# Graph network of four layers: three VectorE results of the first layer kept in PSUM tiles

## The chip, the cores and the metric

The kernel runs on one core of a Trainium2 chip. The time is device time in microseconds (us) of one execution; the figure of a kernel is the median of its runs. Five engines work side by side, each on its own queue and in order: TensorE (PE, matrix products and transposes, output to PSUM), VectorE (DVE), ScalarE (ACT), GpSimd (POOL, here the issuer of gathers) and SyncE (SP, the issuer of the other transfers). They meet through semaphores.

## The reference

Four message-passing layers over a graph of 6250 nodes and 100000 edges sorted by destination, 128 features, each followed by a residual sum and a layer norm. The change touches the first layer alone:

```python
bf = jnp.exp(-gamma * (dist[:, None] - muk) ** 2)
bf = _ssp(bf @ W1 + b1)          # _ssp(x) = softplus(x) - log 2
bf = _ssp(bf @ W2 + b2)
cut = _smooth_cutoff(dist)[:, None]
msg = h[src] * edge_feat * bf * cut
node_h = jax.ops.segment_prod(msg, dst, num_segments=N)
return _ssp(node_h @ W3 + b3)
```

The stage at hand computes `msg` and the running product of `msg` along the edges of one destination, from which a later stage picks the last edge of each node.

## The kernel before

`program` runs the stages one after the other, with a barrier between them. The first layer's edge stage is `filter_products`. Features lie on the 128 partitions and edges along the free dimension. The 100352 padded edges go in 98 groups of GE = 1024 edges, eight tiles of 128. `over_groups` has every engine loop over the same step numbers, and in step s `s.ago(k)` is group s − k, so the stages of a group are spread over several steps. Within a step each engine takes its work in the order of the code.

One group passes through these operations:

- SyncE loads the distances, broadcast to all partitions (`dist`, L499), the source indices (`idx`, L501), the edge features (`ef`, L506) and a mask that is 0 where a new destination begins and 1 elsewhere (`keep`, L507); five steps later it stores the result (L511).
- GpSimd gathers the source rows, eight indirect DMAs of 128 rows into `G` (`gather_group`, L433).
- ScalarE makes the radial basis (L538, L541).
- TensorE makes the first product into z1 (psA, L572). Each product is two halves of 512 columns.
- ScalarE and VectorE make the softplus: `softplus_parts` (L455, L457, L459) writes parts1, and L639 takes the maximum of it and z1 + b1 into `sp1`.
- The same once more: second product into z2 (psB, L578), `softplus_parts` into parts2, and L613 writes `sp2`.
- L618 subtracts log 2 and multiplies by the edge features into `prod`.
- L628 scales the gathered rows by the cutoff into `Gc`. TensorE turns `Gc`, eight transposes of 128 × 128, into gt (psD, L591), as edges have to lie along the free dimension.
- L622 multiplies `prod` and gt into `D`; L634 makes `D0` = D × keep, L642 `D1` = D − D0, and the scan L647 computes run[i] = D0[i] × run[i − 1] + D1[i], started with the last column of the scan before.
- TensorE turns `run` back (psC, L584), and ScalarE copies it out (L555).

PSUM holds four tiles of 128 × 1024 fp32, each used once: psA = z1, psB = z2, psC = back, psD = gt. In SBUF `sp2`, `prod`, `Gc`, `D`, `D0`, `D1`, `parts1` and `parts2` are single; `rbf`, `sp1`, `G`, `ef`, `keep`, `run` have two buffers.

The order of work is written out by hand. In step s VectorE does L613, L618 and L622 for group s − 3, L628 for s − 2, L634 for s − 3, L639 for s − 1, and L642 and the scan L647 for s − 3. In step s TensorE does the first product for s − 1, the second for s − 2, the turning back for s − 4 and the turning of the gathered rows for s − 2. In step s ScalarE does L538 and L541 for s, the softplus of z1 for s − 1, that of z2 for s − 2 and the copy for s − 4.

Semaphores count these: `sp2_ok` (L613), `prod_ok` (L618), `D_ok` (three a group: L622, L634, L642), `run_ok` (L647), `turned` (L591), `scaled` (L628), `z1_ok`, `z2_ok`, `sp1_ok`, `parts1_ok`, `parts2_ok`. Before the change the second product waits for `sp2_ok` (L576), the turning of group n for `D_ok` at 3n − 2, which is L622 of group n − 1 (L589), and L613 for `prod_ok` of the group before (L612). The first product waits for `rbf_ok` and for `sp1_ok` of the group before (L569, L570).

Of the kernel before, what the change touches and what calls it, by code (L numbers as in the profile page):

```python
# [18 lines left out]
ALU = mybir.AluOpType  # L19
# [5 lines left out]
P = 128  # L25
# [3 lines left out]
GE = GT * P  # L29
# [19 lines left out]
LN2 = float(np.log(2.0))  # L49
# [30 lines left out]
def over_groups(eng, body, lag):  # L80

    for i in range(2 * PAIRS0):
        body(Step(i // 2, i % 2))
    with eng.Fori(PAIRS0, NG // 2) as pair:
        body(Step(pair, 0))
        body(Step(pair, 1))
    for i in range(NG, NG + lag):
        body(Step(i // 2, i % 2))


def wait_pos(eng, sem, count):

    if not (isinstance(count, int) and count <= 0):
        eng.wait_ge(sem, count)
# [32 lines left out]
def bcast(ap, axis, n):  # L127

    shape = list(ap.shape)
    shape.insert(axis, n)  # L130
    return ap.unsqueeze(axis).broadcast_to(shape)


def psum_half(ps, h):
    return ps[:, 512 * h:512 * h + 512]
# [326 lines left out]
def filter_products(nc, g, d):  # L462

    with ExitStack() as c:
        sb = lambda n, s, t=F32: c.enter_context(nc.sbuf_tensor(n, s, t))
# [4 lines left out]
        b1, b2, mu, neg_mu, lift1, lift2, clamp = (sb(x, [P, 1]) for x in ("b1", "b2", "mu", "neg_mu", "lift1", "lift2", "clamp0"))  # L470
        dist, idx, ef, G = two("dist", [P, GE]), two("idx", [P, GT], I32), two("ef", [P, GE]), two("G", [P, GE])
        sq, rbf, parts1, sp1 = sb("sq", [P, GE]), two("rbf", [P, GE]), sb("parts1", [P, GE]), two("sp1_", [P, GE])
        parts2, sp2, prod = sb("parts2", [P, GE]), sb("sp2", [P, GE]), sb("prod", [P, GE])
        keep = two("keep", [P, GE], BF16)
        Gc, D, D0, D1 = (sb(x, [P, GE]) for x in ("Gc", "D", "D0", "D1"))
        run, rows = two("run", [P, GE]), two("rows_sb", [P, GE])
        weights, vec = sem("weights"), sem("vec")
        dist_in, idx_in, ef_in, G_in, stored = (two_sems(x) for x in ("dist_in", "idx_in", "ef_in", "G_in", "stored"))
# [2 lines left out]
        scaled, sp2_ok, prod_ok, turned, D_ok, run_ok, back_ok, rows_ok = (  # L481
            sem(x) for x in ("scaled", "sp2_ok", "prod_ok", "turned", "D_ok", "run_ok", "back_ok", "rows_ok"))
# [3 lines left out]
        z1, z2, back, gt = g.psA, g.psB, g.psC, g.psD  # L486
        at = {}

        with nc.Block() as block:
# [69 lines left out]
            @block.tensor  # L559
            def _(eng):  # L560

                eng.wait_ge(weights, 80)
                eng.wait_ge(vec, 1)
                eng.matmul(shift, w2[:, :], ones_col[:, :], start=True, stop=True).then_inc(shift_ok, 1)
                eng.wait_ge(vec, 5)

                def step(s):
                    if (t := s.ago(1)) is not None:
                        eng.wait_ge(rbf_ok, t.n + 1)  # L569
                        wait_pos(eng, sp1_ok, t.n)  # L570
                        for h in range(2):
                            ins = eng.matmul(psum_half(z1, h), w1[:, :], rbf[t.slot][:, 512 * h:512 * h + 512], start=True, stop=True)  # L572
                        ins.then_inc(z1_ok, 1)
                    if (t := s.ago(2)) is not None:
                        eng.wait_ge(sp1_ok, t.n + 1)
                        wait_pos(eng, sp2_ok, t.n)  # L576
                        for h in range(2):
                            ins = eng.matmul(psum_half(z2, h), w2[:, :], sp1[t.slot][:, 512 * h:512 * h + 512], start=True, stop=True)  # L578
                        ins.then_inc(z2_ok, 1)
                    if (t := s.ago(4)) is not None:  # L580
                        eng.wait_ge(run_ok, t.n + 1)
                        wait_pos(eng, rows_ok, t.n)
                        for k in range(GT):
                            ins = eng.transpose(back[:, P * k:P * k + P], run[t.slot][:, P * k:P * k + P], g.ident[:, :])  # L584
                        ins.then_inc(back_ok, 1)
                    if (t := s.ago(2)) is not None:

                        eng.wait_ge(scaled, t.n + 1)
                        wait_pos(eng, D_ok, 3 * t.n - 2)  # L589
                        for k in range(GT):  # L590
                            ins = eng.transpose(gt[:, P * k:P * k + P], Gc[:, P * k:P * k + P], g.ident[:, :])  # L591
                        ins.then_inc(turned, 1)
                over_groups(eng, step, 4)

            @block.vector
            def _(eng):
                eng.memset(zeros[:, :], 0.0).then_inc(zero_ok, 1)
                eng.wait_ge(weights, 80)
                eng.memset(ones_col[:, :], 1.0).then_inc(vec, 1)
                eng.memset(clamp[:, :], CLAMP).then_inc(vec, 1)  # L600
                eng.tensor_scalar(neg_mu[:, :], mu[:, :], -1.0, None, ALU.mult).then_inc(vec, 1)
                eng.tensor_scalar(lift1[:, :], b1[:, :], -1.0, CLAMP, ALU.mult, ALU.add).then_inc(vec, 1)

                eng.wait_ge(shift_ok, 1)
                eng.scalar_tensor_tensor(b2[:, :], shift, -LN2, b2[:, :], ALU.mult, ALU.add).then_inc(b2_ok, 1)
                eng.wait_ge(b2_ok, 1)
                eng.tensor_scalar(lift2[:, :], b2[:, :], -1.0, CLAMP, ALU.mult, ALU.add).then_inc(vec, 1)

                def step(s):
                    if (t := s.ago(3)) is not None:  # L610
                        eng.wait_ge(parts2_ok, 3 * t.n + 3)
                        wait_pos(eng, prod_ok, t.n)  # L612
                        eng.scalar_tensor_tensor(sp2[:, :], z2[:, :], b2[:, 0:1], parts2[:, :], ALU.add, ALU.max).then_inc(sp2_ok, 1)  # L613

                        eng.wait_ge(sp2_ok, t.n + 1)
                        eng.wait_ge(ef_in[t.slot], 16 * (t.pair + 1))
                        wait_pos(eng, D_ok, 3 * t.n)
                        eng.scalar_tensor_tensor(prod[:, :], sp2[:, :], -LN2, ef[t.slot][:, :], ALU.add, ALU.mult).then_inc(prod_ok, 1)  # L618

                        eng.wait_ge(prod_ok, t.n + 1)  # L620
                        eng.wait_ge(turned, t.n + 1)
                        eng.tensor_tensor(D[:, :], prod[:, :], gt[:, :], ALU.mult).then_inc(D_ok, 1)  # L622
                    if (t := s.ago(2)) is not None:

                        eng.wait_ge(G_in[t.slot], 16 * GT * (t.pair + 1))
                        wait_pos(eng, turned, t.n)
                        tiles = lambda m: m.rearrange("p (k f) -> p k f", k=GT)
                        eng.tensor_tensor(tiles(Gc[:, :]), tiles(G[t.slot][:, :]), bcast(g.cut[:, bass.ds(t.n * GT, GT)], 2, F),  # L628
                                          ALU.mult).then_inc(scaled, 1)
                    if (t := s.ago(3)) is not None:  # L630
                        eng.wait_ge(D_ok, 3 * t.n + 1)
                        eng.wait_ge(keep_in[t.slot], 16 * (t.pair + 1))
                        wait_pos(eng, run_ok, t.n)
                        eng.tensor_tensor(D0[:, :], D[:, :], keep[t.slot][:, :], ALU.mult).then_inc(D_ok, 1)  # L634
                    if (t := s.ago(1)) is not None:

                        eng.wait_ge(parts1_ok, 3 * t.n + 3)
                        wait_pos(eng, z2_ok, t.n - 1)
                        eng.scalar_tensor_tensor(sp1[t.slot][:, :], z1[:, :], b1[:, 0:1], parts1[:, :], ALU.add, ALU.max).then_inc(sp1_ok, 1)  # L639
                    if (t := s.ago(3)) is not None:  # L640
                        eng.wait_ge(D_ok, 3 * t.n + 2)
                        eng.tensor_tensor(D1[:, :], D[:, :], D0[:, :], ALU.subtract).then_inc(D_ok, 1)  # L642

                        eng.wait_ge(D_ok, 3 * t.n + 3)
                        wait_pos(eng, back_ok, t.n - 1)
                        initial = 1.0 if isinstance(t.n, int) and t.n == 0 else run[1 - t.slot][:, GE - 1:GE]
                        eng.tensor_tensor_scan(run[t.slot][:, :], D0[:, :], D1[:, :], initial, ALU.mult, ALU.add).then_inc(run_ok, 1)  # L647
                over_groups(eng, step, 3)


# [963 lines left out]
def program(nc, d):  # L1614
    with ExitStack() as c:
# [12 lines left out]
        setup(nc, g, d)  # L1628
        scan_masks(nc, g, d)
        filter_products(nc, g, d)  # L1630
        g.recv = sb("recv", [P, RW])
        node_stage(nc, g, d, 0)
# [75 lines left out]
```

## Time and profile before

| | |
|---|---|
| median of 3 runs | 7014.16 us (7007.3 to 7023.95) |
| the profiled execution | 7018.46 us, span 7016.7 us |
| TensorE matmul, busy | 4274.3 us (61%) |
| TensorE weight load, busy | 3438.2 us (49%) |
| VectorE, busy | 3919.0 us (56%) |
| ScalarE, busy | 3000.3 us (43%) |
| GpSimd, busy | 4624.6 us (66%) |
| granted TensorE clock, mean | 0.727 |
| stage `filter_products` | about 340 to 1572 us |

Busy time is a sum over all stages, which have different limits; for the change the stage's own rows count. An idle time in brackets in a timeline is the engine's wait just before the instruction, and behind the arrow stands what ended it. The granted clock is 1.00 at TensorE's 2.4 GHz and 0.50 at 1.2 GHz.

### The profile page before, as it was taken

The page shows a single profiled execution, that of the slowest core. Times are in us where ns is not written, and L with a number is a line of the kernel's source. Part 1 is how long each engine was busy: PE and PEld are TensorE (multiplying, and loading weights), DVE is VectorE, ACT ScalarE, POOL GpSimd, SP SyncE. Part 2 cuts the span into 40 slices and gives each one's busy share as a digit, 9 for nine tenths or more (in the row PEclk, how much of TensorE's full clock was granted, in tenths as well). Part 3 has the DMA queues.
Part 4 walks back from the last instruction along what each step waited for, and adds up shares of the span by engine and source line. Part 5 has one row for each costly group of instructions (what it writes and reads, how often), then busy time and mean ns, then how long its engine had stood idle before and what let it go on. Part 6 is the DMA issues. An engine that isn't in the chain of part 4 may idle for free. (4 is left out here: it accounts for less than half of the span.)

```text
span 7016.7 us, 92835 instructions
## 1 busy us (share of the span) xinstructions
PE 4274.3 (61%) x22399; PEld 3438.2 (49%) x22400; DVE 3919.0 (56%) x6495; ACT 3000.3 (43%) x4664; POOL 4624.6 (66%) x3785
## 2 busy tenths in 40 slices
PE   5166666656888888883366666633545666663353
PEld 3133333324666666663256666633545666662352
DVE  9288888884555555553231111135554777776555
ACT  5187777762444444441100000005942555552693
POOL 8577777765588888886337777733535777772355
PEclk5587777875888888886555555557977888886897
DMA  0366666651455555555215555533523666662442
GB/s 9 86 196 194 190 189 189 188 174 36 91 91 95 94 90 95 94 90 99 59 44 131 131 130 129 131 84 105 143 73 105 172 175 173 173 177 84 117 143 70
DMA packets 951605, 848.89 MB, mean 121 GB/s; under 512 B 130040, under 2 KB 803856, under 8 KB 951546
## 3 DMA queue, kind: packets, MB, share of 16 engines
q1 hardware_dynamic: 712634, 582.58, 27.9%
q0 software_dynamic: 199136, 226.81, 18.0%
q10 hardware_dynamic: 39776, 38.80, 1.8%
q8 instruction: 27, 0.44, 0.0%
q14 instruction: 32, 0.26, 0.0%
HBM read 609.37 MB, written 238.50 MB: 121 GB/s over the span
## 5 line engine op out<-in xcount | busy, mean ns | idle before, releaser
L1054 POOL DMA_INDIRECT sums<-fs_total_a,fs_to_a x392 | 616.5, 1573 | 231.1 <-ACT fs_total_a L1071 112.1
L1054 POOL DMA_INDIRECT sums<-fs_total_b,fs_to_b x392 | 619.3, 1580 | 119.4 <-issue 98.0
L433 POOL DMA_INDIRECT G_a<-in_x,idx_a x392 | 480.3, 1225 | 188.4 <-issue 129.8
L433 POOL DMA_INDIRECT G_b<-in_x,idx_b x392 | 476.8, 1216 | 124.1 <-issue 124.1
L1584 POOL TENSOR_TENSOR ws_msg_a<-ws_V_a,scores 128x1024 f32<-128x1024 f32 x98 | 187.4, 1912 | 513.1 <-DMA ws_V_a<-rows 319.5
L433 POOL DMA_INDIRECT ea_G_a<-table,ea_idx_a x392 | 411.9, 1051 | 141.1 <-issue 130.1
L433 POOL DMA_INDIRECT as_G_a<-table_heads,as_idx_a x392 | 375.4, 958 | 139.0 <-issue 117.9
L433 POOL DMA_INDIRECT ea_G_b<-table,ea_idx_b x392 | 377.1, 962 | 119.5 <-issue 119.5
L433 POOL DMA_INDIRECT as_G_b<-table_heads,as_idx_b x392 | 374.1, 954 | 119.5 <-issue 118.9
L1243 PE MATMUL psA<-ed,as_hotT_a 128*128 x1568 | 342.2, 355 | 174.9 <-DVE as_e L1256 152.6
L1501 ACT COPY sm_stage<-psA 112x896 f32<-112x896 f32 x2 | 1.8, 905 | 1043.8 <-PE psA L1481 1043.8
L1243 PE MATMUL psA<-ed,as_hotT_b 128*128 x1568 | 342.2, 355 | 158.9 <-DVE as_e L1256 158.9
L1243 PEld LDWEIGHTS psA<-ed,as_hotT_a 128*128 128x128 f32 x1568 | 338.2, 332 | 179.0 <-issue 179.0
L1243 PEld LDWEIGHTS psA<-ed,as_hotT_b 128*128 128x128 f32 x1568 | 338.2, 332 | 163.0 <-issue 163.0
L1016 DVE TENSOR_TENSOR fs_away<-fs_away,fs_first 128x8 f32<-128x8 f32 x98 | 16.4, 167 | 595.1 <-DMA sums<-fs_total_b,fs_to_b 303.1
L1556 PE MATMUL psA<-ws_hot_a,ws_msg_a 128*128 128x128 f32 x1568 | 203.9, 284 | 200.1 <-DVE ws_acc_b L1607 154.2
L1325 PE MATMUL psA<-ea_we,ea_ef_a 128*128 128x128 f32 x784 | 175.1, 414 | 244.2 <-DMA ea_ef_a<-in_ef 244.2
L1556 PE MATMUL psB<-ws_hot_b,ws_msg_b 128*128 128x128 f32 x1568 | 201.6, 282 | 150.1 <-DVE ws_acc_b L1607 74.7
L1556 PEld LDWEIGHTS psA<-ws_hot_a,ws_msg_a 128*128 128x128 f32 x1568 | 185.7, 195 | 218.3 <-DVE ws_acc_b L1607 171.2
L1584 POOL TENSOR_TENSOR ws_msg_b<-ws_V_b,scores 128x1024 f32<-128x1024 f32 x98 | 187.3, 1912 | 159.2 <-PE psB L1556 158.1
L1325 PEld LDWEIGHTS psA<-ea_we,ea_ef_a 128*128 128x128 f32 x784 | 161.8, 315 | 253.3 <-issue 241.5
L1556 PEld LDWEIGHTS psB<-ws_hot_b,ws_msg_b 128*128 128x128 f32 x1568 | 183.7, 193 | 168.1 <-DVE ws_acc_b L1607 83.4
(414 smaller groups left out, 13094.8 us busy)
## 6 DMA issues: line engine op xcount, KB each, us to landing
ws_V_a<-rows SPq DMA_DIRECT2D x98, 512.0 KB
ws_V_b<-rows SPq DMA_DIRECT2D x98, 512.0 KB
dist_a<-in_ew SPq DMA_DIRECT2D x49, 512.0 KB, 6.0
dist_b<-in_ew SPq DMA_DIRECT2D x49, 512.0 KB
ef_a<-in_ef SPq DMA_DIRECT2D x49, 512.0 KB
ef_b<-in_ef SPq DMA_DIRECT2D x49, 512.0 KB
rows<-rows_sb_a SPq DMA_DIRECT2D x49, 512.0 KB
rows<-rows_sb_b SPq DMA_DIRECT2D x49, 512.0 KB, 5.6
```

What stands on the lines that cost most here:

```text
L433: pool.indirect_dma_start(rows[t.slot][:, k * width:(k + 1) * width], None, table, bass.IndirectOffsetOnAxis(ap=idx[t.slot][:, k:k + 1], a ...
L1016: eng.tensor_tensor(away[:, :], away[:, :], first[:, :], ALU.mult).then_inc(first_ok, 1)
L1054: pool.indirect_dma_start(d["sums"][k % NA], bass.IndirectOffsetOnAxis(ap=to[t.slot][:, k:k + 1], axis=0), total[t.slot][:, P * k:P * k + ...
L1243: ins = eng.matmul(dst_s[:, HEADS * k:HEADS * k + HEADS], hotT[t.slot][:, b, P * k:P * k + P], g.ed[:, :, :].rearrange("p b h -> p (b h)") ...
L1325: ins = eng.matmul(proj[u.slot][:, P * k:P * k + P], ef[u.slot][:, P * k:P * k + P], we[:, :], start=True, stop=True)
L1501: eng.copy(stage[:, h, :, :], seg_ps[h][0:SEGC, 0:SEGN * P].rearrange("t (k p) -> t k p", p=P)).then_inc(stage_ok, 1)
L1556: ins = eng.matmul(win[t.slot][:, P * k:P * k + P], msg[t.slot][:, P * k:P * k + P], hot[t.slot][:, P * k:P * k + P], start=True, stop=True)
L1584: pool.tensor_tensor(msg[t.slot][:, :].rearrange("p (k h f) -> p (k h) f", h=HEADS, f=HD), V[t.slot][:, :].rearrange("p (k h f) -> p (k h) ...
```

## The change

`sp2`, `D` and `D1` are no longer tiles of their own. L613 writes its result over z2 (psB), L618 reads it there. L622 writes the product over gt (psD), L634 reads gt, L642 writes D1 over it, and the scan reads it there. Three waits follow: the second product of a group now waits for `prod_ok` of the group before, the turning of group n for `run_ok` of group n − 1, and L613's wait for `prod_ok` is gone. TensorE's order within a step is the same, with the turning of the gathered rows last. The program has as many compute instructions and DMAs as before.

```diff
--- before.py
+++ after.py
@@ -470,9 +470,9 @@
         b1, b2, mu, neg_mu, lift1, lift2, clamp = (sb(x, [P, 1]) for x in ("b1", "b2", "mu", "neg_mu", "lift1", "lift2", "clamp0"))
         dist, idx, ef, G = two("dist", [P, GE]), two("idx", [P, GT], I32), two("ef", [P, GE]), two("G", [P, GE])
         sq, rbf, parts1, sp1 = sb("sq", [P, GE]), two("rbf", [P, GE]), sb("parts1", [P, GE]), two("sp1_", [P, GE])
-        parts2, sp2, prod = sb("parts2", [P, GE]), sb("sp2", [P, GE]), sb("prod", [P, GE])
+        parts2, prod = sb("parts2", [P, GE]), sb("prod", [P, GE])
         keep = two("keep", [P, GE], BF16)
-        Gc, D, D0, D1 = (sb(x, [P, GE]) for x in ("Gc", "D", "D0", "D1"))
+        Gc, D0 = sb("Gc", [P, GE]), sb("D0", [P, GE])
         run, rows = two("run", [P, GE]), two("rows_sb", [P, GE])
         weights, vec = sem("weights"), sem("vec")
         dist_in, idx_in, ef_in, G_in, stored = (two_sems(x) for x in ("dist_in", "idx_in", "ef_in", "G_in", "stored"))
@@ -573,7 +573,7 @@
                         ins.then_inc(z1_ok, 1)
                     if (t := s.ago(2)) is not None:
                         eng.wait_ge(sp1_ok, t.n + 1)
-                        wait_pos(eng, sp2_ok, t.n)
+                        wait_pos(eng, prod_ok, t.n)
                         for h in range(2):
                             ins = eng.matmul(psum_half(z2, h), w2[:, :], sp1[t.slot][:, 512 * h:512 * h + 512], start=True, stop=True)
                         ins.then_inc(z2_ok, 1)
@@ -586,7 +586,7 @@
                     if (t := s.ago(2)) is not None:
 
                         eng.wait_ge(scaled, t.n + 1)
-                        wait_pos(eng, D_ok, 3 * t.n - 2)
+                        wait_pos(eng, run_ok, t.n)
                         for k in range(GT):
                             ins = eng.transpose(gt[:, P * k:P * k + P], Gc[:, P * k:P * k + P], g.ident[:, :])
                         ins.then_inc(turned, 1)
@@ -609,17 +609,16 @@
                 def step(s):
                     if (t := s.ago(3)) is not None:
                         eng.wait_ge(parts2_ok, 3 * t.n + 3)
-                        wait_pos(eng, prod_ok, t.n)
-                        eng.scalar_tensor_tensor(sp2[:, :], z2[:, :], b2[:, 0:1], parts2[:, :], ALU.add, ALU.max).then_inc(sp2_ok, 1)
+                        eng.scalar_tensor_tensor(z2[:, :], z2[:, :], b2[:, 0:1], parts2[:, :], ALU.add, ALU.max).then_inc(sp2_ok, 1)
 
                         eng.wait_ge(sp2_ok, t.n + 1)
                         eng.wait_ge(ef_in[t.slot], 16 * (t.pair + 1))
                         wait_pos(eng, D_ok, 3 * t.n)
-                        eng.scalar_tensor_tensor(prod[:, :], sp2[:, :], -LN2, ef[t.slot][:, :], ALU.add, ALU.mult).then_inc(prod_ok, 1)
+                        eng.scalar_tensor_tensor(prod[:, :], z2[:, :], -LN2, ef[t.slot][:, :], ALU.add, ALU.mult).then_inc(prod_ok, 1)
 
                         eng.wait_ge(prod_ok, t.n + 1)
                         eng.wait_ge(turned, t.n + 1)
-                        eng.tensor_tensor(D[:, :], prod[:, :], gt[:, :], ALU.mult).then_inc(D_ok, 1)
+                        eng.tensor_tensor(gt[:, :], prod[:, :], gt[:, :], ALU.mult).then_inc(D_ok, 1)
                     if (t := s.ago(2)) is not None:
 
                         eng.wait_ge(G_in[t.slot], 16 * GT * (t.pair + 1))
@@ -631,7 +630,7 @@
                         eng.wait_ge(D_ok, 3 * t.n + 1)
                         eng.wait_ge(keep_in[t.slot], 16 * (t.pair + 1))
                         wait_pos(eng, run_ok, t.n)
-                        eng.tensor_tensor(D0[:, :], D[:, :], keep[t.slot][:, :], ALU.mult).then_inc(D_ok, 1)
+                        eng.tensor_tensor(D0[:, :], gt[:, :], keep[t.slot][:, :], ALU.mult).then_inc(D_ok, 1)
                     if (t := s.ago(1)) is not None:
 
                         eng.wait_ge(parts1_ok, 3 * t.n + 3)
@@ -639,12 +638,12 @@
                         eng.scalar_tensor_tensor(sp1[t.slot][:, :], z1[:, :], b1[:, 0:1], parts1[:, :], ALU.add, ALU.max).then_inc(sp1_ok, 1)
                     if (t := s.ago(3)) is not None:
                         eng.wait_ge(D_ok, 3 * t.n + 2)
-                        eng.tensor_tensor(D1[:, :], D[:, :], D0[:, :], ALU.subtract).then_inc(D_ok, 1)
+                        eng.tensor_tensor(gt[:, :], gt[:, :], D0[:, :], ALU.subtract).then_inc(D_ok, 1)
 
                         eng.wait_ge(D_ok, 3 * t.n + 3)
                         wait_pos(eng, back_ok, t.n - 1)
                         initial = 1.0 if isinstance(t.n, int) and t.n == 0 else run[1 - t.slot][:, GE - 1:GE]
-                        eng.tensor_tensor_scan(run[t.slot][:, :], D0[:, :], D1[:, :], initial, ALU.mult, ALU.add).then_inc(run_ok, 1)
+                        eng.tensor_tensor_scan(run[t.slot][:, :], D0[:, :], gt[:, :], initial, ALU.mult, ALU.add).then_inc(run_ok, 1)
                 over_groups(eng, step, 3)
 
 
```

## Rows read from the trace of the kernel before

**Rows 1.** Windows view over the first layer's stage; columns end in granted clock, DMA share, GB/s.

```profile
340.00:1572.00 1232.00, 778.71 (x2352) 393.14 (x2352) 1046.98 (x784) 934.03 (x882) 941.93 (x768) 0.78 0.62 190
```

**Rows 2.** Timeline of VectorE over one step (start us, us, engine, line).

```profile
1009.30 1.26 DVE L613 SCALAR_TENSOR_TENSOR sp<-psB,b,parts 128x1024 f32<-128x1024 f32 x1
...
1012.03 1.22 DVE L622 TENSOR_TENSOR D<-prod,psD 128x1024 f32<-128x1024 f32 x1
1014.63 1.23 DVE L628 TENSOR_TENSOR Gc<-G_a,cut 128x1024 f32<-128x1024 f32 x1 [1.38 <-DMA G_a<-in_x,idx_a]
...
1016.91 1.28 DVE L639 SCALAR_TENSOR_TENSOR sp__b<-psA,b,parts 128x1024 f32<-128x1024 f32 x1
1018.11 1.22 DVE L642 TENSOR_TENSOR D<-D 128x1024 f32<-128x1024 f32 x1
1019.36 2.35 DVE L647 TENSOR_TENSOR_SCAN run_b<-D,run_a 128x1024 f32<-128x1024 f32 x1
1021.63 1.26 DVE L613 SCALAR_TENSOR_TENSOR sp<-psB,b,parts 128x1024 f32<-128x1024 f32 x1
```

**Rows 3.** Groups of VectorE by line, 380 to 1530 us (busy, mean ns, idle before).

```profile
L628 DVE TENSOR_TENSOR Gc<-G_a,cut 128x1024 f32<-128x1024 f32 x47 | 57.6, 1225 | 63.6 <-DMA G_a<-in_x,idx_a 63.6
L628 DVE TENSOR_TENSOR Gc<-G_b,cut 128x1024 f32<-128x1024 f32 x47 | 57.5, 1224 | 46.2 <-DMA G_b<-in_x,idx_b 46.2
```

**Rows 4.** Timeline of GpSimd under the same step.

```profile
1016.99 0.94 POOL L433 DMA_INDIRECT G_b<-in_x,idx_b  x1 [0.31 <-issue]
1018.24 1.90 POOL L433 DMA_INDIRECT G_b<-in_x,idx_b  x1 [0.30 <-issue]
1020.44 2.02 POOL L433 DMA_INDIRECT G_b<-in_x,idx_b  x1 [0.30 <-issue]
```

**Rows 5.** Timeline of VectorE, first and last of the 98 scans.

```profile
373.45 2.29 DVE L647 TENSOR_TENSOR_SCAN run_a<-D 128x1024 f32<-128x1024 f32 x1
...
1564.26 2.35 DVE L647 TENSOR_TENSOR_SCAN run_b<-D,run_a 128x1024 f32<-128x1024 f32 x1
```

**Rows 6.** Timeline of TensorE at either level of its clock.

```profile
1035.38 3.75 PE L578 MATMUL psB<-sp__a,w 128*128 128x512 f32 x4 [2.94 <-DVE sp L613]
...
1041.92 1.09 PE L591 MATMUL psD<-ident,Gc 128*128 128x128 f32 x8 [1.08 <-DVE Gc L628]
1044.27 1.95 PE L572 MATMUL psA<-rbf_a,w 128*128 128x512 f32 x4 [1.25 <-DVE sp__b L639]
```

**Rows 7.** Timeline at the stage's start, TensorE to ScalarE to VectorE.

```profile
345.86 3.75 PE L572 MATMUL psA<-rbf_a,w 128*128 128x512 f32 x4 [29.86 <-ACT rbf_a L541]
...
349.65 1.11 ACT L455 ACTIVATE parts<-psA,lift 128x1024 f32<-128x1024 f32 x1 [1.60 <-PE psA L572]
...
351.97 1.06 ACT L459 ACTIVATE parts<-parts 128x1024 f32<-128x1024 f32 x1
...
353.06 1.28 DVE L639 SCALAR_TENSOR_TENSOR sp__a<-psA,b,parts 128x1024 f32<-128x1024 f32 x1 [36.68 <-ACT parts L459]
...
354.49 3.75 PE L572 MATMUL psA<-rbf_b,w 128*128 128x512 f32 x4 [4.88 <-DVE sp__a L639]
```

**Rows 8.** Windows view, bursts of TensorE and the gaps before them.

```profile
354.49:358.50 4.01, 4.01 (x5) 1.82 (x6) 0.99 (x1) 0.89 (x2) 1.88 (x2) 0.50 1.05 382
1010.70:1014.00 3.30, 3.30 (x4) 1.38 (x5) 2.45 (x2) 2.78 (x3) 2.69 (x3) 0.50 0.24 60
1032.45:1034.60 2.15, 0.00 (x0) 0.00 (x0) 2.15 (x2) 0.51 (x1) 1.85 (x2) 1.00 1.00 289
1035.40:1041.25 5.85, 5.44 (x12) 2.87 (x12) 3.13 (x3) 4.70 (x5) 4.62 (x5) 0.50 0.23 63
1041.60:1046.20 4.60, 3.02 (x12) 1.54 (x12) 4.57 (x5) 4.48 (x5) 3.85 (x3) 1.00 0.94 275
1049.00:1054.90 5.90, 5.90 (x16) 3.60 (x17) 4.55 (x4) 5.65 (x6) 4.62 (x5) 0.50 0.32 65
```

**Rows 9.** Timeline of TensorE after the last scan.

```profile
1566.67 1.97 PE L584 MATMUL psC<-ident,run_b 128*128 128x128 f32 x8 [6.63 <-DVE run_b L647]
```

## The prediction

> **What bounds the kernel now.** I began with the windows view to find the stage that the diff touches. It is the first layer's stage, about 340 to 1572 us [rows 1]; everything else is left alone. Inside it the 98 groups of 1024 edges run as a pipeline, and the steadiest mark of a step is VectorE's scan (L647). The first starts at 373.45 and the last at 1564.26 us [rows 5], 97 steps of 12.276 us. The whole question is what this step becomes; each 0.1 us of it is worth 9.7 us of the kernel.
>
> Next comes the timeline of VectorE over one step [rows 2]. From L613 to the next L613 are 12.33 us, and the engine is idle for 1.38 of them, before L628, which waits for the gathered rows. Its own work with its small gaps is 12.33 − 1.38 = 10.95 us. The groups by line say that this is no single case: L628 waited 63.6 + 46.2 us for gathers, in 94 steps, and no other wait of VectorE is of that size [rows 3]. So the gather sets the step. Its timeline says why: one gather of 128 rows takes 0.94 us, but 1.90 and 2.02 us where it runs under L642 and the scan [rows 4, 2]. Both of these read two tensors from SBUF. The slow gathers end 0.7 to 0.8 us after such an instruction has ended (1020.14 against 1019.33, 1022.46 against 1021.71), so they were held until then.
>
> The Trainium skill has a rule on this ("SBUF — State Buffer", Who interferes with whom): a VectorE instruction with two SBUF inputs contends with a GpSimd instruction that reads SBUF, but not with one that only writes, and a `tensor_tensor` is there taken not to hold up the making of DMA descriptors. The first half fits the rows; by the second half the gathers would not be relieved, and that is a rival below.
>
> **The change, part by part.** Three results move from SBUF to PSUM: sp2 into z2 (L613), D and D1 into gt (L622, L642). Of the five instructions with two SBUF tensor inputs (L618, L628, L634, L642, L647) only L628 is left. Eight gathers then cost 8 × (0.94 + 0.30) = 9.92 us, and 11.1 if one is held under L628 for its 1.2 us [rows 4, 3]. That takes the gathers off the path: the wait of 1.38 us goes.
>
> Price of the new places: no instruction of before writes PSUM from VectorE. From the nearest rows, L622 reads PSUM and takes 1.22 us, and L642 reads SBUF alone and takes 1.22 too [rows 2]. I take nothing for it. The lower bound is nothing as well: the element rate is the same in both rows. The upper bound is that reading and writing one PSUM tile goes at the scan's pace: 2.35 − 1.22 = 1.13 us more for each of L613, L622 and L642 [rows 2].
>
> The Trainium skill prices a VectorE instruction with a PSUM operand at 62 cycles more than one of SBUF alone ("VectorE: DVE Perf Modes", the section on the TRN2 errata), about 0.065 us. Rows 2 show L622 and L642 equal, so the trace does not bear it out; by that price the sum would be some 12 us higher, for L642 and the scan on the path.
>
> Lost covers: VectorE no longer waits for prod_ok before L613 (that wait was free). TensorE's second product (L578) waits for prod_ok in place of sp2_ok, some 1.3 us later, yet by 2.73 us after the scan at the latest, where L622 starts [rows 2]; it will then stand behind other work of TensorE, so it costs nothing. ef and keep are released by the same counts as before, nothing is moved on SyncE's or GpSimd's queues, and neither issues one DMA more or fewer.
>
> **The wait that is added** is the one that counts. D1 and the scan now read gt, so the turning of the next group (L591) may start only when the scan of the group before has ended (run_ok). It used to start behind L622 and L628. TensorE runs in order, and behind the turning stands the first product of a newer group (L572), behind that the second (L578) and the turning back (L584). ScalarE's softplus (L455 to L459) waits for the first product, VectorE's L639 for the softplus, and behind L639 stand L642 and the next scan. This is a ring within one step: scan, turning, first product, softplus, L639, L642, scan. Its length:
> - scan's end to TensorE: 1566.67 − 1566.61 = 0.06 [rows 9, 5]
> - turning: 1.09 at the upper level of the clock (2.4 GHz) [rows 6], 1.97 at the lower (1.2 GHz), as the eight transposes of rows 9 show
> - first product: 1.95 [rows 6] or 3.75 [rows 7]
> - its end to ScalarE 0.04; L455's start to L459's end 353.03 − 349.65 = 3.38; to L639 0.03 [rows 7]
> - L639's start to the scan's end: 1021.71 − 1016.91 = 4.80 [rows 2].
>
> Without TensorE that is 0.06 + 0.04 + 3.38 + 0.03 + 4.80 = 8.31 us. TensorE adds 3.04 at the upper level (ring 11.35) or 5.72 at the lower (ring 14.03). Either is above VectorE's own 10.95 and the gathers' 11.1, so the ring sets the step, and TensorE's clock sets the ring.
>
> **Which clock?** Granted was 0.78 on average in this stage [rows 1], a mix of both levels. The windows view shows the pattern: TensorE idle from 1032.45 to 1034.60 still at 1.00, and the burst that follows at 0.50 [rows 8]. After gaps of 4.88 us [rows 7, 8] and 6.63 us [rows 9] the work also ran at the lower level. In the changed kernel TensorE's whole work stands in one burst behind the scan: turning, both products, turning back, in that order, some 8.4 us (0.06 + 5.27 from below + 1.95 + 1.1). Then it has nothing until the next scan ends, a gap of about 5 us in every step. So I expect the lower level at the start of each burst, just where the ring runs through it. It rises within the burst: four bursts of before stood at 0.50 for 4.01, 3.30, 5.85 and 5.90 us [rows 8], mean 4.77. In 4.77 us at the lower level 4.77 of the 5.72 are done; the remaining 0.95 takes 0.95 × 3.04 / 5.72 = 0.50 at the upper. TensorE's part is 5.27, the step 8.31 + 5.27 = 13.58 us.
>
> Inside it nothing else is late. L622 needs the turning 2.73 us after the scan's end and has it after 2.03. ScalarE has some 10 us of work a step (two softplus of 3.38, and three more of about 1.1). L639 could start 6.23 us after the scan (1016.91 − 1009.30 − 1.38), but its softplus comes after 0.06 + 5.27 + 0.04 + 3.38 + 0.03 = 8.78: VectorE waits some 2.5 us there, in place of 1.2 for the gather.
>
> **Sum:** (13.58 − 12.276) × 97 = +126 us. The profiled execution took 7018.46 us (span 7016.7), so it would be 7145; against the median of the three runs, 7014.16, it is **7141 us**.
>
> **The rivals.**
> 1. *The clock stays up, the gathers are relieved* (the faster side). If the level is upper whenever the scan ends, the ring is 11.35 and the step gains 0.92 us: −90 us, 6924. The point of decision is the lower level's stay within turning and first product: under 2.0 us the change gains (8.31 + 3.04 + 0.47 × 2.0 = 12.28). For it: bursts of before that follow a gap of 1.2 us do run at 1.95 [rows 6]. Against it: the gap of 5 us. 7%.
> 2. *The clock stays up, the gathers are not relieved.* They keep the step at 12.28, above a ring of 11.35: no change, 7014. This is the second half of the rule on SBUF made good, and with it rows 4 would need another cause. Together with a clock that is low for only about 2 us, 5%.
> 3. *Work in place in PSUM is slow.* With 1.13 us more for L642 the ring is 14.71, +236 us, 7250; VectorE's own work would be 14.3. 6%. No row shows VectorE writing PSUM, but ScalarE and VectorE read it at full pace.
> 4. *The change does nothing*, because the new wait is always met early. That can't be: the turning stood before the scan in every step, and now stands behind it.
>
> **How the numbers follow.** My case has 82%. Its bounds come from the stay at the lower level: 3.30 us gives 8.31 + 3.30 + 1.29 = 12.90, +60 us, 7075; a stay beyond 5.72 us gives 14.03, +170 us, 7184. With rival 3 the upper end is 7250. Left out are rivals 1 and 2. A measurement here can tell about 0.2%, 14 us, from no change. Faster 0.07, same 0.05, slower 0.88.
>
> **What would show it.** Right: scans 13 to 14 us apart; L591's releaser is the scan (L647), no longer L628; L639 waits for L459 in nearly every step, 2 us and more; L628's wait for gathers is gone; single gathers at about 0.94, a few longer; L591 and the first part of L572 mostly at the lower level, and a lower granted clock at each scan's end. Wrong in the clock: scans 11.4 apart and the turning at 1.09. Wrong in the price of PSUM: L613, L622 or L642 well over 1.26 us. Wrong in the gathers: L628 still waits.

## The result, and the profile after

| | before | changed |
|---|---|---|
| median | 7015.99 us (4 runs) | 7139.06 us (7135.99 to 7144.04, 4 runs) |
| ratio | | 1.0176, 95% interval 1.0159 to 1.0194: slower |
| span of the profiled execution | 7016.7 us | 7142.2 us |
| first and last scan of the stage | 373.45, 1564.26 us | 372.08, 1685.48 us |
| step, from these (97 steps) | 12.276 us | 13.540 us |

The scans' stretch grew by 1313.4 − 1190.81 = 122.6 us, the span by 125.5 us. So nearly all of the loss is in this stage. The page of the changed kernel, by its engine row, its GpSimd and clock slices and its span:

```profile
span 7142.2 us, 92738 instructions
...
PE 4264.0 (60%) x22399; PEld 3508.3 (49%) x22400; DVE 3941.8 (55%) x6495; ACT 3002.0 (42%) x4664; POOL 4398.9 (62%) x3785
...
POOL 8555555555288888888327777751535777773355
PEclk5577777776688888887555555556986888886797
```

GpSimd is busy for less (4398.9 us against 4624.6), as single gathers have become shorter, and the kernel is slower all the same.

The groups of VectorE by line, 380 to 1530 us, show what it waits for now (busy, mean ns, idle before and its releaser; the lines of the changed kernel lie one lower from L613 on, so L638 is L639 of before):

```profile
L612 DVE SCALAR_TENSOR_TENSOR psB<-psB,b,parts 128x1024 f32<-128x1024 f32 x84 | 106.5, 1268 | 0.0
L641 DVE TENSOR_TENSOR psD<-psD,D 128x1024 f32<-128x1024 f32 x85 | 103.9, 1222 | 0.0
L621 DVE TENSOR_TENSOR psD<-prod,psD 128x1024 f32<-128x1024 f32 x84 | 103.2, 1229 | 2.9
...
L638 DVE SCALAR_TENSOR_TENSOR sp__b<-psA,b,parts 128x1024 f32<-128x1024 f32 x43 | 55.2, 1284 | 112.5 <-ACT parts L459 112.5
L638 DVE SCALAR_TENSOR_TENSOR sp__a<-psA,b,parts 128x1024 f32<-128x1024 f32 x42 | 53.9, 1283 | 112.4 <-ACT parts L459 112.4
...
L627 DVE TENSOR_TENSOR Gc<-G_b,cut 128x1024 f32<-128x1024 f32 x42 | 51.2, 1219 | 0.0
```

The wait for gathered rows before L627, 109.8 us in [rows 3], is gone for both buffers. In its place L638 waits for the softplus (L459), 112.5 + 112.4 us in 85 steps, 2.65 us in each. The three instructions that write PSUM, L612, L621 and L641, take 1.268, 1.229 and 1.222 us. The gathers:

```profile
L433 POOL DMA_INDIRECT G_a<-in_x,idx_a x340 | 320.8, 944 | 272.3 <-DVE Gc L627 169.8 <-issue 102.5
L433 POOL DMA_INDIRECT G_b<-in_x,idx_b x337 | 319.0, 946 | 240.2 <-issue 240.2
```

A gather is 0.945 us on average, 8 × (0.945 + 0.30) = 9.96 us a step, and GpSimd now waits for VectorE to free the buffer (169.8 us in this stretch). The timeline of one step of the changed kernel, all engines, shows the ring:

```profile
998.38 2.35 DVE L646 TENSOR_TENSOR_SCAN run_a<-D,run_b,psD 128x1024 f32<-128x1024 f32 x1
...
1000.65 1.27 DVE L612 SCALAR_TENSOR_TENSOR psB<-psB,b,parts 128x1024 f32<-128x1024 f32 x1
...
1000.88 1.94 PE L591 MATMUL psD<-ident,Gc 128*128 128x128 f32 x8 [5.99 <-DVE run_a L646]
...
1002.61 3.37 PE L572 MATMUL psA<-rbf_b,w 128*128 128x512 f32 x4
1003.39 1.23 DVE L621 TENSOR_TENSOR psD<-prod,psD 128x1024 f32<-128x1024 f32 x1
...
1004.53 1.22 DVE L627 TENSOR_TENSOR Gc<-G_a,cut 128x1024 f32<-128x1024 f32 x1
...
1005.82 1.88 PE L578 MATMUL psB<-sp__a,w 128*128 128x512 f32 x4
...
1006.10 1.11 ACT L455 ACTIVATE parts<-psA,lift 128x1024 f32<-128x1024 f32 x1 [3.99 <-PE psA L572]
...
1006.55 0.94 POOL L433 DMA_INDIRECT G_a<-in_x,idx_a  x1 [4.05 <-DVE Gc L627]
...
1008.42 1.06 ACT L459 ACTIVATE parts<-parts 128x1024 f32<-128x1024 f32 x1
...
1009.51 1.28 DVE L638 SCALAR_TENSOR_TENSOR sp__b<-psA,b,parts 128x1024 f32<-128x1024 f32 x1 [2.63 <-ACT parts L459]
...
1010.71 1.22 DVE L641 TENSOR_TENSOR psD<-psD,D 128x1024 f32<-128x1024 f32 x1
...
1011.97 2.35 DVE L646 TENSOR_TENSOR_SCAN run_b<-D,run_a,psD 128x1024 f32<-128x1024 f32 x1
...
1014.47 1.94 PE L591 MATMUL psD<-ident,Gc 128*128 128x128 f32 x8 [5.90 <-DVE run_b L646]
```

Follow it: the scan ends at 1000.73, the turning (L591) starts at 1000.88 (0.15), turning and first product (L572) end at 1005.98 (5.10), the softplus starts at 1006.10 (0.12) and ends at 1009.48 (3.38), L638 starts at 1009.51 (0.03), and the next scan ends at 1014.32 (4.81). The sum is 13.59 us, the whole step. Steps of 13.59 and 13.72 us alternate; the mean of all 97, 13.54, is below both because the first three and the last three steps are shorter (the last is 8.61). And the windows view of the same stretch (granted clock is the third number from the end):

```profile
340.00:1700.00 1360.00, 755.71 (x2352) 451.43 (x2352) 1046.26 (x788) 934.94 (x882) 728.80 (x772) 0.75 0.56 173
1000.73:1005.40 4.67, 4.52 (x12) 3.01 (x13) 4.42 (x5) 1.26 (x2) 1.46 (x2) 0.50 1.04 364
1005.75:1008.60 2.85, 2.82 (x13) 1.51 (x11) 1.13 (x1) 2.44 (x3) 1.75 (x2) 1.00 0.15 35
1008.60:1012.30 3.70, 0.00 (x0) 0.00 (x0) 2.75 (x3) 3.64 (x4) 2.79 (x4) 1.00 0.21 53
1012.45:1014.32 1.87, 0.00 (x0) 0.00 (x0) 1.87 (x2) 1.87 (x3) 1.26 (x3) 0.50 0.63 107
1014.32:1019.10 4.78, 4.63 (x12) 3.11 (x13) 4.54 (x4) 1.44 (x2) 1.61 (x2) 0.50 1.04 360
```

After the scan the clock is 0.50 for 4.67 us, in which the turning and most of the first product run, 1.00 while the second product and the turning back run, and it is still 1.00 up to 1012.30, in the gap, in which TensorE does nothing. From 1012.45 it is 0.50, some 1.9 us before the scan ends, so the next burst begins at the lower level again.

### The profile page after: what moved, and what is told of

It reads as the page before. It is cut to its first block and busy times, and to the rows that moved or that the text cites. A ratio compares the mean times of both kernels' runs of the same rounds, so it can differ in the third digit from the quotient of the medians.

```text
span 7142.2 us, 92738 instructions
## 1 busy us (share of the span) xinstructions
PE 4264.0 (60%) x22399; PEld 3508.3 (49%) x22400; DVE 3941.8 (55%) x6495; ACT 3002.0 (42%) x4664; POOL 4398.9 (62%) x3785
## 5 line engine op out<-in xcount | busy, mean ns | idle before, releaser
L433 POOL DMA_INDIRECT G_a<-in_x,idx_a x392 | 369.9, 944 | 360.3 <-DVE Gc L627 201.7
L433 POOL DMA_INDIRECT G_b<-in_x,idx_b x392 | 370.8, 946 | 279.3 <-issue 279.3
L591 PE MATMUL psD<-ident,Gc 128*128 128x128 f32 x784 | 188.4, 421 | 572.9 <-DVE run_a L646 289.9
L591 PEld LDWEIGHTS psD<-ident,Gc 128*128 128x128 f32 x784 | 152.4, 222 | 595.0 <-issue 595.0
```

The source lines that it names most:

```text
L433: pool.indirect_dma_start(rows[t.slot][:, k * width:(k + 1) * width], None, table, bass.IndirectOffsetOnAxis(ap=idx[t.slot][:, k:k + 1], a ...
```

## The experiments

The step is the mean between the first and the last of the 98 scans, as above; ratios are to the kernel before on the same chip, with their 95% intervals. On the first experiments' chip the kernel before took 7042.51 us, on that of the later ones 7016.01 us, so times are compared by ratio. The times in the expectations start from the 7014 us of the first table; e1's 1.0171, for one, is 7134 us there.

| kernel | ratio to before | step, us |
|---|---|---|
| changed kernel | 1.0176 [1.0159, 1.0194] | 13.54 |
| e1, the wait alone | 1.0171 [1.0154, 1.0188] | 13.55 |
| e2, changed, turning early | 0.9799 [0.9783, 0.9816] | 10.87 |
| e3, before, turning early | 0.9991 [0.9982, 1.0001] | 12.29 |
| e4, changed, gap half filled | 0.9981 [0.9971, 0.9991] | 12.19 |
| e5, changed, gap filled | 0.9881 [0.9863, 0.9900] | 11.28 |
| e6, changed, D1 in SBUF | 0.9908 [0.9889, 0.9926] | 11.59 |
| e7, before, sp2 in PSUM | 0.9955 [0.9940, 0.9971] | 11.97 |
| e8, e6 with turning early | 0.9898 [0.9877, 0.9918] | 11.56 |

**e1: the wait alone.** On the kernel before:

```diff
                         eng.wait_ge(scaled, t.n + 1)
-                        wait_pos(eng, D_ok, 3 * t.n - 2)
+                        wait_pos(eng, run_ok, t.n)
```

> The kernel before with one edit: the turning of group n waits for the scan of group n - 1 (run_ok) in place of L622 of it; sp2, D and D1 stay in SBUF. Ring theory (the added wait alone costs the time): the ring of scan, turning, first product, softplus, L639, L642, scan is whole, the step is 13.5 to 13.7 us, 7130 to 7150 us. Rival (results held in PSUM are what is slow, or something else of the new placement): the step stays at 12.28 us, 7010 to 7025 us.

It took 7160.18 us, 1.0171, a step of 13.55: the changed kernel's loss, with every result still in SBUF. The groups of VectorE by line, 500 to 1400 us:

```profile
L639 DVE SCALAR_TENSOR_TENSOR sp__b<-psA,b,parts 128x1024 f32<-128x1024 f32 x33 | 42.4, 1284 | 87.4 <-ACT parts L459 87.4
L639 DVE SCALAR_TENSOR_TENSOR sp__a<-psA,b,parts 128x1024 f32<-128x1024 f32 x33 | 42.4, 1284 | 88.9 <-ACT parts L459 88.9
```

The same 2.7 us a step of waiting for the softplus. The wait for the scan alone gives the whole loss, within the intervals; with the ring closed, the placement in PSUM neither costs nor gains anything that shows. The gathers of e1 still took 1.16 us on average, against 0.945 in the changed kernel, and the step was the same: they no longer set it.

**e2: the turning early.** On the changed kernel, with no wait altered, the block of the turning moves up in TensorE's step:

```diff
                         ins.then_inc(z1_ok, 1)
+                    if (t := s.ago(3)) is not None:
+                        eng.wait_ge(scaled, t.n + 1)
+                        wait_pos(eng, run_ok, t.n)
+                        for k in range(GT):
+                            ins = eng.transpose(gt[:, P * k:P * k + P], Gc[:, P * k:P * k + P], g.ident[:, :])
+                        ins.then_inc(turned, 1)
                     if (t := s.ago(2)) is not None:
                         eng.wait_ge(sp1_ok, t.n + 1)
...
-                    if (t := s.ago(2)) is not None:
-
-                        eng.wait_ge(scaled, t.n + 1)
-                        wait_pos(eng, run_ok, t.n)
-                        for k in range(GT):
-                            ins = eng.transpose(gt[:, P * k:P * k + P], Gc[:, P * k:P * k + P], g.ident[:, :])
-                        ins.then_inc(turned, 1)
```

> The changed kernel with TensorE's order altered: the turning stands right behind the first product of a newer group and ahead of the second product, no longer last in the step. All waits stay. Ring theory: the first product is no longer behind the scan, the ring is open, and with the gathers relieved VectorE's own work sets the step, 10.95 to 11.2 us: 6885 to 6920 us, over 1% under the kernel before. Rival (the wait for the scan costs the time wherever it stands in the order): near the changed kernel, 7100 us or more. Rival (the gathers are not relieved by the placement in PSUM): 12.28 us a step, about 7015 us.

It took 6898.99 us, 0.9799: 2.0% faster than the kernel before, the fastest version of this study. Its timeline (L637, L640, L645 are sp1, D1 and the scan; L578 is now the turning and L584 the second product):

```profile
1001.27 1.27 DVE L637 SCALAR_TENSOR_TENSOR sp__a<-psA,b,parts 128x1024 f32<-128x1024 f32 x1
...
1002.60 1.98 PE L572 MATMUL psA<-rbf_b,w 128*128 128x512 f32 x4 [1.80 <-DVE sp__a L637]
...
1003.81 2.35 DVE L645 TENSOR_TENSOR_SCAN run_a<-D,run_b,psD 128x1024 f32<-128x1024 f32 x1
...
1006.21 1.09 PE L578 MATMUL psD<-ident,Gc 128*128 128x128 f32 x8 [1.63 <-DVE run_a L645]
...
1007.55 1.23 DVE L616 SCALAR_TENSOR_TENSOR prod<-psB,ef_b 128x1024 f32<-128x1024 f32 x1 [0.21 <-DVE psB L611]
...
1008.92 3.36 PE L584 MATMUL psB<-sp__a,w 128*128 128x512 f32 x4 [1.62 <-DVE prod L616]
...
1009.95 1.22 DVE L626 TENSOR_TENSOR Gc<-G_a,cut 128x1024 f32<-128x1024 f32 x1
...
1010.09 1.89 POOL L433 DMA_INDIRECT G_b<-in_x,idx_b  x1 [0.30 <-issue]
```

The first product runs at 1002.60, before the scan, and only the turning waits for the scan's end, 1006.21, needed by L620 at 1008.81. The second product was at the lower level here (3.36 us). Over 500 to 1400 us ScalarE waited 0.95 us a step for it, and this cost nothing: VectorE waited for the softplus 1.2 us in 83 steps. VectorE has no wait left but 0.2 us for its own results. The one gather of the step that is held is at 1010.09, under L626, the last instruction with two SBUF inputs.

**e3: the same order on the kernel before**, tiles and waits unchanged (the diff is e2's, with `D_ok` at 3n − 2).

> The kernel before with the same altered order of TensorE, the turning behind the first product of a newer group; tiles and waits as before. If the held gathers set the step of before, the order is worth nothing here: step 12.28 us, 7005 to 7025 us. Rival (the order of TensorE is itself worth something, and e2's gain is its): under 6980 us.

7037.09 us, 0.9991. L627, the L628 of before, waits for gathers as before (500 to 1400 us):

```profile
L627 DVE TENSOR_TENSOR Gc<-G_a,cut 128x1024 f32<-128x1024 f32 x36 | 44.1, 1225 | 54.5 <-DMA G_a<-in_x,idx_a 54.5
```

So the order is worth nothing where the gathers set the step, and e2's gain needs both halves: the tiles in PSUM relieve the gathers, the order keeps the ring open.

**e4 and e5: more work for TensorE.** On the changed kernel, ahead of the turning back, products that nobody reads (e4 has four, e5 six; the output is the same):

```diff
                         wait_pos(eng, rows_ok, t.n)
+                        for h in (0, 1, 0, 1):
+                            eng.matmul(psum_half(back, h), w1[:, :], run[t.slot][:, 512 * h:512 * h + 512], start=True, stop=True)
```

> The changed kernel with work added: four extra products of 512 columns a step (w1 with the scan's result, into psC, overwritten by the turning back), about 3.9 us at the upper level, ahead of the turning back. They fill TensorE's gap before the scan's end; the output is the same. Clock theory: with a gap of 1 to 2 us the level stays up, turning and first product take 3.04 us, the ring is 11.35 to 11.6 us, 6925 to 6955 us, though TensorE does more work. Rival (the ring has its length whatever the clock does, or the level falls all the same): 7135 us or more.

7025.97 us, 0.9981: faster than the changed kernel, but its step fell by 1.35 us where 1.9 to 2.2 were expected. The expectation had a gap of 1 to 2 us; the four products took 3.4 us, not 3.9, and left 2.1 to 2.6 us. The timeline of TensorE (L584 is the added work, L593 the turning):

```profile
1001.98 1.88 PE L572 MATMUL psA<-rbf_a,w 128*128 128x512 f32 x4
...
1008.92 1.04 PE L586 MATMUL psC<-ident,run_b 128*128 128x128 f32 x8
1012.45 1.06 PE L593 MATMUL psD<-ident,Gc 128*128 128x128 f32 x8 [2.49 <-DVE run_a L648]
1013.35 3.40 PE L572 MATMUL psA<-rbf_b,w 128*128 128x512 f32 x4
...
1026.13 1.88 PE L572 MATMUL psA<-rbf_a,w 128*128 128x512 f32 x4
```

There are two kinds of step. In one the first product took 1.88 us and the step 11.4; in the other, here the next, the clock fell right behind the turning, the first product took 3.40 and the step 12.8 us (turning to turning, 1012.45 to 1025.23). So the level still fell in some steps and not in others. Hence e5:

> As e4, with six extra products in place of four, about 5.4 us a step, so that TensorE's gap shrinks from 2.5 to some 0.7 us. In e4 steps of 11.3 us, with the first product at 1.88, stood beside steps of 13.0 us, where the clock had fallen. Clock theory: the level stays up in every step, all are 11.3 to 11.6 us, about 100 us under the changed kernel's ring sum and 1.5 to 3% under the changed kernel, some 1 to 1.5% under the kernel before. Rival (it is the turning's start after a wait, not the gap, that costs, or the extra work itself gets in the way): a step of 12.2 us or more, as e4 or slower.

```profile
1003.49 5.31 PE L584 MATMUL psC<-run_b,w 128*128 128x512 f32 x12
1008.64 1.04 PE L586 MATMUL psC<-ident,run_b 128*128 128x128 f32 x8
1010.45 1.07 PE L593 MATMUL psD<-ident,Gc 128*128 128x128 f32 x8 [0.77 <-DVE run_a L648]
1011.35 1.88 PE L572 MATMUL psA<-rbf_b,w 128*128 128x512 f32 x4
```

The windows view of 400 to 1400 us:

```profile
400.00:1400.00 1000.00, 936.67 (x3181) 477.36 (x3180) 942.81 (x709) 852.15 (x796) 669.62 (x707) 1.00 0.72 209
```

With gaps of 0.7 to 0.8 us the granted clock is 1.00 throughout. Each first product took 1.88 us, and nearly all steps 11.27 or 11.36 us. It took 6928.68 us, 0.9881. TensorE does some 5 us more work a step than in the changed kernel, and the kernel is 2.9% faster (0.9881 / 1.0176 = 0.971). That is the clock's share of the ring, shown by itself: 13.54 − 11.28 = 2.26 us a step.

**e6: D1 back in SBUF**, so that the turning waits for L642 of the group before and the scan is outside the ring. On the changed kernel:

```diff
-                        wait_pos(eng, run_ok, t.n)
+                        wait_pos(eng, D_ok, 3 * t.n)
...
-                        eng.tensor_tensor(gt[:, :], gt[:, :], D0[:, :], ALU.subtract).then_inc(D_ok, 1)
+                        eng.tensor_tensor(D1[:, :], gt[:, :], D0[:, :], ALU.subtract).then_inc(D_ok, 1)
...
-                        eng.tensor_tensor_scan(run[t.slot][:, :], D0[:, :], gt[:, :], initial, ALU.mult, ALU.add).then_inc(run_ok, 1)
+                        eng.tensor_tensor_scan(run[t.slot][:, :], D0[:, :], D1[:, :], initial, ALU.mult, ALU.add).then_inc(run_ok, 1)
```

> The changed kernel with D1 back in SBUF: the scan reads D0 and D1 from SBUF, and the turning of group n waits for L642 of group n - 1, not for its scan; TensorE's order as in the changed kernel. Ring theory: the scan's 2.35 us leaves the ring, which is then about 11.2 us with the clock low and 9.0 with it high; VectorE's own work (10.9) and the gathers, held by the scan alone, set 10.9 to 11.4 us: 1.2 to 1.9% under the kernel before. Rival (the wait behind another instruction of VectorE is no cheaper): near the changed kernel. Rival (the scan alone holds the gathers as L642 and the scan did together): 12.2 us a step.

6947.10 us, 0.9908, a step of 11.59: the long ring is gone, but the gain is under the expected 1.2% and the step above the expected 10.9 to 11.4. Something else stands at 11.5 us, and e7 and e8 say what.

**e7: sp2 alone in PSUM**, on the kernel before:

```diff
-                        wait_pos(eng, sp2_ok, t.n)
+                        wait_pos(eng, prod_ok, t.n)
...
-                        wait_pos(eng, prod_ok, t.n)
-                        eng.scalar_tensor_tensor(sp2[:, :], z2[:, :], b2[:, 0:1], parts2[:, :], ALU.add, ALU.max).then_inc(sp2_ok, 1)
+                        eng.scalar_tensor_tensor(z2[:, :], z2[:, :], b2[:, 0:1], parts2[:, :], ALU.add, ALU.max).then_inc(sp2_ok, 1)
...
-                        eng.scalar_tensor_tensor(prod[:, :], sp2[:, :], -LN2, ef[t.slot][:, :], ALU.add, ALU.mult).then_inc(prod_ok, 1)
+                        eng.scalar_tensor_tensor(prod[:, :], z2[:, :], -LN2, ef[t.slot][:, :], ALU.add, ALU.mult).then_inc(prod_ok, 1)
```

> The kernel before with sp2 alone in PSUM; D and D1 in SBUF, turning released as before. If the gathers are held by L642 and the scan (two SBUF inputs each), this changes nothing for them: 12.28 us a step, within 0.3% of the kernel before. Rival (each instruction with two SBUF inputs costs the gathers its share, L618 too): 0.3 to 1% faster.

6985.28 us, 0.9955. The expectation, within 0.3% of the kernel before, failed and the rival was right: one instruction less with two SBUF inputs (L618) is 0.30 us a step.

**e8: e6 with e2's order.**

> e6 with the turning behind the first product, as in e2. Only L628 and the scan have two SBUF inputs. Against e2 (10.87 us a step) it tells what the scan alone does to the gathers: by their sum, 9.92 us and about 1.1 us held, they reach VectorE's 10.9 only just: 10.9 to 11.2 us a step, up to 0.4% slower than e2. Rival (one held gather is enough to set the step): 11.5 us or more, over 0.8% slower than e2.

6942.60 us, 0.9898, a step of 11.56, which is e6's: with the ring open or not, the same time, so it is not the ring. Against e2 it is 0.9898 / 0.9799 = 1.010, where at most 0.4% was expected, and again the rival was right. The gathers of e2, e7 and e8, one group of each (500 to 1400 us; busy, mean ns, idle before):

```profile
L433 POOL DMA_INDIRECT G_a<-in_x,idx_a x329 | 342.8, 1042 | 109.3 <-issue 109.3
```

```profile
L433 POOL DMA_INDIRECT G_a<-in_x,idx_a x298 | 353.8, 1187 | 101.8 <-issue 101.8
```

```profile
L433 POOL DMA_INDIRECT G_a<-in_x,idx_a x311 | 347.9, 1119 | 105.9 <-issue 105.9
```

GpSimd's idle time is 0.30 to 0.34 us a gather in each of them, all of it "issue", so it never waits for another engine. With the means of the other buffer's gathers (1.062, 1.187, 1.158 us), eight gathers and their gaps are 8 × 1.052 + 2.4 = 10.8 us in e2, 8 × 1.187 + 2.4 = 11.9 in e7, 8 × 1.138 + 2.4 = 11.5 in e8, which are their steps but for 0.1. In e2 this says less, as VectorE is busy throughout there and the held gather ends when L626 lets it. In e8 VectorE has waits again: in 77 steps 20 us for gathered rows and 33 us for the softplus. The second is probably the gathers' too, by a longer way: SyncE's queue loads new indices (L501) only when the buffer's last gather has landed, `dist` (L499) stands behind that, and ScalarE waited 145.7 us for `dist`, against 20.0 us in e2.

Taken gather by gather over 500 to 1400 us (what each took over 0.94 us, put down to what VectorE ran 0.25 us after its start), e8 lost 1.47 us a step under the scan alone, where the kernel before lost 1.11 under the scan and 0.76 under L642. What a gather loses depends on which begins first. The timeline of e8:

```profile
903.96 0.94 POOL L433 DMA_INDIRECT G_a<-in_x,idx_a  x1 [0.30 <-issue]
904.12 2.35 DVE L645 TENSOR_TENSOR_SCAN run_a<-D,run_b 128x1024 f32<-128x1024 f32 x1
...
916.05 2.35 DVE L645 TENSOR_TENSOR_SCAN run_b<-D,run_a 128x1024 f32<-128x1024 f32 x1
...
916.36 2.80 POOL L433 DMA_INDIRECT G_b<-in_x,idx_b  x1 [0.30 <-issue]
```

The gather that began 0.16 us ahead of the scan took its 0.94 us; the one that began 0.31 us behind the scan's start took 2.80 and ended 0.76 us after it. In e8 each scan held one gather, and all 77 ended 0.75 or 0.76 us after the scan, so they took 1.8 to 3.0 us. In the kernel before, the gather that meets L642 comes first, and the next one begins 1.0 to 1.1 us into the scan in every step, where only some 1.1 us are lost. Without L642 it begins anywhere in the scan's first 1.3 us. This is why the expectation of e8, which took those 1.1 us for the scan alone, and that of e6 came out too low.

## Why the prediction was right, point by point

It said 7141 us and a step of 13.58; 7139.06 us and 13.54 were measured. The mechanism is the one that was forecast; that the numbers agree so closely is in part luck, as some sizes were off and made up for one another.

- **What sets the step of before**: the gathers, held by instructions with two SBUF inputs. Shown by e2, e3, e7 and e8, and in the changed kernel by gathers of 0.94 us while VectorE runs everything but L627. By the Trainium skill's rule ("SBUF — State Buffer", Who interferes with whom) the descriptors of a gather would not have been held by a `tensor_tensor`; for indirect gathers these runs show that they are held, 1.9 us against 0.94. One thing is narrower than the prediction has it: only a gather that begins under such an instruction is held. L628 has two SBUF inputs as well, and beside it 66 gathers of the kernel before that began up to 0.3 us ahead of it took 0.94 or 0.95 us.
- **The price of PSUM** was taken as nothing. L641 takes 1.222 us against 1.22 of its SBUF form [rows 2], the scan 2.35 both times, and L612, which writes over its input, 1.268 against 1.26. Rival 3 is out. The 0.065 us estimated from the Trainium skill ("VectorE: DVE Perf Modes", the section on the TRN2 errata) do not show in these rows.
- **The ring**: confirmed by the timeline to 0.1 us and by e1, which has nothing but the wait. Two terms were a little off and cancelled: scan to turning 0.15 us, not 0.06, and product to softplus 0.12, not 0.04 (+0.17); TensorE's part 5.10, not 5.27 (−0.17), as the first product began 1.73 us after the turning's start (1002.61 − 1000.88) and not 1.97.
- **The clock**: at the lower level at the start of every burst, as said. It rose 4.87 to 4.94 us after the scan's end in each of 87 steps (from the 9th to the 95th), where the prediction took 4.77. This owes something to luck. The 4.77 is a mean of four values from 3.30 to 5.90 us, and these are the lengths of windows that stop short of the rise. In the trace of before the level rose at 358.82, 1014.18, 1041.49 and 1055.14 us, which is 4.33, 3.48, 6.09 and 6.14 us behind the four starts in [rows 8]. Their mean, 5.01, would have given a step of 13.70 us, against 13.65 on average in the steady part. Rivals 1 and 2 needed a clock that stays up, and e5 shows what rival 1 would have given: 11.28 us a step where it said 11.35.
- **VectorE's wait** before L639 was forecast at some 2.5 us and is 2.65.
- **The gap** of TensorE was forecast at about 5 us and is 5.9: the burst is shorter, 7.7 us instead of 8.4.

The scan's hold on the gathers when it stands alone was mis-sized in the expectations of e6 and e8; the prediction had no such term.

## What to carry to other kernels

A buffer that is saved is a wait that is added: ask for which instruction's end the next writer now waits, and what stands behind that writer on its own in-order queue. Here the relief was real (1.4 us a step, 2.0% with e2's order) and was lost because one waiting transpose group stood in front of a product that the softplus needs; move the waiting work behind what others wait for. And when a step becomes a ring through TensorE, cost it at the clock that TensorE will have after the gap that the ring itself makes.

## What was not expected of the hardware

- Both kernels with the closed ring keep an exact rhythm: from the 9th to the 95th scan the steps alternate between 13.59 and 13.72 us (within 0.01), with the same mean, 13.653 us, in the changed kernel and in e1, though e1's gathers are 1.16 us and the changed kernel's 0.945. The alternation is mostly not the clock's. The steps of e2 alternate too (10.86 and 10.94 us), and those of e5 at a granted clock of 1.00 (11.27 and 11.36): in every kernel here VectorE's idle time before the scan is 0.12 us when it writes `run_a` and 0.04 when it writes `run_b`.
- What is left for the clock is its place: it rises within 0.07 us of the same point of every step in both kernels with the ring. In e2, whose steps are as regular, it rises anywhere from 0.2 to 11.6 us behind a scan. The likely reading is that the moments at which the clock may change and the length of the ring hold each other; this was not tested. If so, the ring's length is not only the sum of its terms, and part of the agreement with the forecast sum is luck.
- More work on TensorE made the kernel 2.9% faster (e5).
- In e4 gaps of 2.1 to 2.6 us ahead of the turning were followed by the lower level in 51 of 87 steps, and gaps of 2.46 us by either level; gaps of 0.7 to 0.8 us never were (e5). What decides in between stays open.
